# A graph kernel's bucket-count row: read by DVE from an SBUF bf16 copy, with ACT making the copy and clearing the PSUM row

**Trace summary.** How to read it: one execution, slowest core, us unless ns; L and a number is a source line. 1 busy time by engine, 2 the same in 40 slices (tenths; PEclk the granted TensorE clock), 3 DMA queues, 4 the chain that set the end, 5 groups by cost and what they waited for, 6 DMA issues and landing times.

```text
span 1429.5 us, 24254 instructions
## 1 busy us (share of the span) xinstructions
PE 1172.4 (82%) x9944; PEld 874.9 (61%) x9944; DVE 787.9 (55%) x951; ACT 594.5 (42%) x2258; POOL 158.6 (11%) x163
## 2 busy tenths in 40 slices
PE   0236888888888787768579999999999999999993
PEld 0125576766676556556466667777666666666772
DVE  6589999999999999987360001221000033222333
ACT  4655878887888888647102000000000000022223
POOL 1121132322222222240000000000000000000000
PEclk9967988899999989989789999999999999999997
DMA  5543565666665454255335665558888888754430
GB/s 114 129 98 126 216 196 195 210 215 201 208 199 206 160 209 144 84 225 212 128 94 155 189 194 161 156 184 288 273 290 291 290 286 280 245 159 133 118 115 18
DMA packets 130967, 264.21 MB, mean 185 GB/s; under 512 B 18992, under 2 KB 77530, under 8 KB 127828
## 3 DMA queue, kind: packets, MB, share of 16 engines
q1 hardware_dynamic: 126494, 252.87, 53.0%
q10 hardware_dynamic: 4334, 9.39, 2.8%
HBM read 180.63 MB, written 81.60 MB: 183 GB/s over the span
## 4 chain that ended last, share of the span: by engine, by line
PE 49%; DVE 37%; ACT 6%; DMA 4%; issue 3%; SPq 1%; ACTq 0%; DVEq 0%
PE banks L790 40%; DVE arena L1043 8%; DVE arena L1041 8%; DVE arena L1009 5%; DVE arena L1074 3%; DVE arena L1005 2%; DMA arena<-in_edge_attr 2%; DMA xa<-in_x 2%; PE banks L804 1%; DVE arena L998 1%; PE banks L689 1%; DVE r_t L1000 1%; ACT arena L573 1%; DMA sim_sum<-arena 1%; ACT arena L481 1%
## 5 line engine op out<-in xcount | busy, mean ns | idle before, releaser
L790 PE MATMUL banks<-arena 125*128 125x375 bf16 (+3 forms) x2750 | 443.2, 320 | 14.2 <-ACT arena L573 14.2
L790 PEld LDWEIGHTS banks<-arena 125*128 125x128 bf16 (+1 forms) x2750 | 309.5, 113 | 143.5 <-ACT arena L573 20.4
L669 PE MATMUL banks<-arena 128*128 128x375 bf16 x650 | 219.1, 351 | 87.4 <-issue 30.9
L481 ACT CAST arena<-banks 128x750 bf16<-128x750 f32 (+1 forms) x225 | 167.6, 745 | 95.2 <-PE banks L672 81.5
L573 ACT COPY arena<-banks 128x375 f32<-128x375 f32 (+1 forms) x50 | 18.5, 423 | 385.6 <-PE banks L790 385.6
L672 PE MATMUL banks<-arena 128*128 128x125 bf16 x650 | 152.0, 234 | 0.0
L671 PE MATMUL banks<-arena 128*128 128x125 bf16 x650 | 151.9, 234 | 0.0
L647 PE MATMUL gx<-arena 125*128 125x364 bf16 x425 | 85.4, 362 | 76.5 <-DVE arena L1009 76.5
L1041 DVE TENSOR_TENSOR arena<-iota,countsT 128x4992 bf16<-128x4992 bf16 (+2 forms) x50 | 138.0, 2760 | 3.2 <-PE cnt L676 3.2
L1043 DVE TENSOR_TENSOR arena<-arena,countsT 128x4992 bf16<-128x4992 bf16 (+2 forms) x50 | 137.9, 2758 | 1.7
L790 PE MATMUL banks<-arena,xa 125*128 125x375 f32 x500 | 133.9, 426 | 4.2 <-ACT arena L573 4.2
(11 more groups left out here) (208 smaller groups left out, 1507.1 us busy)
## 6 DMA issues: line engine op xcount, KB each, us to landing
arena<-sim_sum SPq DMA_DIRECT2D x50, 1562.5 KB, 6.6
arena<-count_all SPq DMA_DIRECT2D x50, 781.2 KB, 4.5
sim_sum<-arena SPq DMA_DIRECT2D x50, 562.5 KB, 2.8
arena<-in_edge_attr SPq DMA_DIRECT2D x24, 952.0 KB
count_all<-arena SPq DMA_DIRECT2D x25, 781.2 KB, 4.3
count_ctrl<-arena SPq DMA_DIRECT2D x25, 781.2 KB, 5.9
arena<-count_ctrl SPq DMA_DIRECT2D x25, 781.2 KB, 4.5
sim_sum<-arena SPq DMA_DIRECT2D x25, 437.5 KB, 2.5
```

What stands on the lines that cost most here:

```text
L481: nc.scalar.copy(st_c[b % 2][:, :, lo:hi, :], ps[:, 0:hi - lo, B:3 * B].rearrange("p c (m n) -> p m c n", n=B)).then_inc(S["set_out"], 1)
L669: nc.tensor.matmul(to[:, 0:3 * B].rearrange("p (k n) -> p k n", n=B), hot[:, SRC, i, :], hot[:, HI:CTL + 1, i, 0:B], start=first, stop=Fal ...
L790: last = nc.tensor.matmul(acc[h][:, 0:HALF[h]].rearrange("p (b n) -> p b n", n=B), lhs, piece[:, lo:hi, r, :], start=(s == 0 and p3 == 0), ...
```

**Old kernel.**

| what | us |
|---|---|
| median of 3 runs | 1431.27 |
| the profiled execution, its own time | 1431.69 |
| its span | 1429.5 |
| PE busy over the span | 1172.4 (82%) |
| DVE busy | 787.9 (55%) |
| ACT busy | 594.5 (42%) |
| DVE's share of the chain that ended last | 37% |
| PE's share of that chain | 49% |

**Computes.**

```python
agg = jax.ops.segment_sum(x[src], dst, num_segments=x.shape[0])      # layer 0
msg = jnp.where((edge_types == 0)[:, None], m_data, m_ctrl)          # layer 1
agg = jax.ops.segment_sum(msg, dst, num_segments=X.shape[0])
...
# layer 2: messages weighted by a similarity of each edge's attribute row and a question vector
# layer 3: messages by W_msg and an edge type embedding, then a GRU cell
```

**Change tried.** ACT copies `tab` from PSUM to `tab_s` in SBUF as bf16, in one of two buffers, once the sums of the chunk are in (`table_done`), and then clears `tab` in PSUM. This stands in ACT's step behind the copies of the fields of the same chunk, and ahead of the eviction of the first five sets. DVE reads `tab_s` and no longer clears `tab`. Its multiply has the innermost dimension of four elements that its other one-hot operations have. PE waits for the clear (`tab_out`) ahead of `route`.

```diff
+        tab_s = sb("tab_s", [B, 2, KEYS], BF16)
...
@@ ACT, in each step, n = i + 1
+                if 0 <= n < NC:
+
+                    act.wait_ge(S["table_done"], n + 1)
+                    if n >= 2:
+                        act.wait_ge(S["rhs_ready"], n - 1)
+                    nc.scalar.copy(tab_s[:, n % 2, :], tab[0:B, :]).then_inc(S["tab_ready"], 1)
+                    act.wait_ge(S["tab_ready"], n + 1)
+                    nc.scalar.copy(tab, zrow[:, 0:KEYS]).then_inc(S["tab_out"], 1)
@@ PE, route(n)
                 pe.wait_ge(S["rhs_ready"], n + 1)
+                pe.wait_ge(S["tab_out"], n + 1)
@@ DVE, rank_chunk(c)
-                dve.wait_ge(S["table_done"], c + 1)
-                step(v.tensor_tensor(found[:, 0:w, :], one, tab[0:B, :].unsqueeze(1).to_broadcast([B, w, KEYS]), ALU.mult))
-                v.memset(tab, 0.0)
+                dve.wait_ge(S["tab_ready"], c + 1)
+                step(v.tensor_tensor(quads(found[:, 0:w, :], 4), quads(one, 4),
+                                     tab_s[:, c % 2, :].rearrange("p (a b) -> p a b", b=4).unsqueeze(1).to_broadcast([B, w, KEYS // 4, 4]), ALU.mult))
                 step(v.tensor_reduce(r1_t[:, 0:w], found[:, 0:w, :], AXX, ALU.add))
```

More of the change, by code:

```diff
@@ L249, in program @@
         nov_p = gx[0:1, 440:441]
-        names = """ld_edges ld_edges2 ld_x ld_w ld_q iota_done consts keys_done fields_done attr_dead square_done prod_done dots_done
+        names = """tab_ready tab_out ld_edges ld_edges2 ld_x ld_w ld_q iota_done consts keys_done fields_done attr_dead square_done prod_done dots_done
             norm_in norm_out recip_done sims_done fq_done oh_ready table_done ranked rhs_ready routed slots_read slots_out feat_done hot_all
```

**Outcome.** The kernel needs nearly the same time, 0.38% less.

The kernel after takes 1428.05 us (median of 9 runs, 1425.48 to 1428.71), beside 1432.32 us for the kernel before (9 runs, 1430.23 to 1436.51). The ratio is 0.9962, 95% interval 0.9949 to 0.9975: faster by 0.38%, some 5.4 us, where 12.3 us were forecast. The medians alone differ by 4.3 us. The profiled execution had a span of 1423.7 us, 5.8 us less than the 1429.5 us before; it is the fastest of the nine, so 5.8 us is rather the high end.

What follows compares the result with a forecast made beforehand. DVE was taken to bound the loop; a step saves 1.17 - 0.55 - 0.08 = 0.54 us, about 23 times, so 12.4 us, with ACT's work hidden. Forecast 1419.0 us, 8 chances in 10 for 1415.0 to 1425.5 us.

Steps and rivals of the forecast that it cites:

- DVE sets the pace of the loop: In the loop building the dense matrices, DVE is busy 98.39 of 100 us, so time leaving its step shortens the loop.
- The multiply and its gap come to 0.55 us: In DVE's step, the new bf16 multiply takes 0.53 us plus about 0.02 us of gap, replacing 1.17 us with the clear.
- The start of the reduce: In DVE's step, 0.08 us of the reduce's start was hidden behind the clear, and is taken off the saving.
- the count of steps: 24 full chunks and two short ones, the first few gaining nothing, taken as about 23 savings of 0.54 us.
- ACT's new work is hidden: On ACT, copy and clear add about 0.5 us a step, covered by 16 us idle in 100 and a 2.00 us wait.
- The loss through later evictions: ACT's copy delays evictions a microsecond beyond its idle time; about 0.4 us lost a step, about 1441 us; slower by over 0.2%: 0.03.
- The counts are there long before DVE asks: Between ACT and DVE: ACT's place for the copy is near 399.8 us, DVE's next multiply starts at 405.27 us.

**Why the prediction was wrong in its size.**

The main cause: the change puts DVE's count row at a late place in ACT's queue, and in the first three steps ACT reaches the copy long after DVE is free, because ahead of it in the queue stand waits for transfers and ACT's own work for later chunks. DVE then waits 21.7 us in three waits ahead of its multiply. By the start of chunk 3 that has cost 4.3 us. With the new way for the first three chunks alone the kernel took 1436.68 us beside 1432.94 us (ratio 1.0033, 1.0019 to 1.0047); with the whole change and only ACT's copy and clear moved forward in its queue for these chunks it took 1423.97 us (ratio 0.9935, 0.9922 to 0.9948), where the change as made has 0.9962 (0.9949 to 0.9975). With these chunks left in the old way, and the rest as in the change, it took 1425.48 us (ratio 0.9943, 0.9930 to 0.9956).

- **DVE sets the pace of the loop, so what leaves its step shortens the loop: right.** DVE is busy for 98.45 of 100 us after, 98.39 before. From chunk 3 to chunk 24 a step went from 23.68 to 23.22 us.
- **The multiply and its gap come to 0.55 us: right, 0.56 us measured.** The prediction took it from an operation on the same 884 elements with bf16 in SBUF. The instruction's own median duration went from 1068 to 611 ns. The Trainium skill, page "VectorE: DVE Perf Modes", section "The perf-mode tier table", has a `tensor_tensor` at twice the rate on bf16 in SBUF and at the single rate with an operand in PSUM; the traces agree, with 1068 ns for the 884 elements with the f32 row in PSUM and 611 ns with the bf16 row in SBUF. In its section "What auto-detection actually checks" the doubled rate of two-source operations needs every tensor to be 16-bit with step ±1; with the grouping by four taken away the multiply still took 0.61 us, which agrees too. No run tells the type of the row from its memory.
- **The start of the reduce, 0.08 us of it hidden behind the clear: mis-sized.** The 0.08 us stood on no row. The reduce held the chain for 0.94 us behind the clear, and holds it for 1.09 us straight behind the multiply, 0.15 us more. So a step saves 1.17 - 0.56 - 0.15 = 0.46 us and not 0.54 us. From chunk 3 to the last one the kernel gained 10.3 us, not 12.4 us; this term and the count of steps cost 2.1 us together.
- **ACT's new work is hidden, since it has 16 us of idle time in 100: right for a steady step.** A copy of 0.19 us and a clear of 0.21 us were added, and 1.85 us of idle time is still left behind them, where it was 2.00 us. The loss through later evictions, named as the strongest way to the other side, did not come: the steps from chunk 3 on got shorter by the full 0.46 us that DVE's chain had lost, and ACT's waits for PE ahead of its block evictions sum to 76.3 us from 100 to 660 us, 80.7 us before.
- **The counts are there long before DVE asks: this is the step that failed.** It was read from one steady step, where the copy is made near 399 us and DVE asks at 404 to 405 us, and it was taken to hold for all. The prediction allowed for the first steps only that they gain nothing. In them ACT is behind: for chunk 0 it waited 5.03 us for edge attributes, and for chunk 1 another 4.87 us for attributes and 5.51 us for the node features, and behind each wait come its squares, sums or casts (8.2 us for chunk 0 from the end of the wait to the field copies). Of DVE's 21.7 us of waiting, 6.7 us fell together with ACT's waits for transfers and the rest with ACT's own work; the transfer waits also made that work late, and no run takes the two apart. The field copies stand behind all this in ACT's queue, and the new copy behind the field copies. Before, DVE met ACT only at the operation that reads the field copies, and had done 2.5 us (chunk 0) and 4.0 us (chunk 1) of its own work, from the multiply to the lane compare, while ACT was still busy. Now this work starts after the wait: in chunk 1 the field multiply starts at 67.28 us instead of 63.02 us. The lateness goes round once more: PE routes chunk 1 later, ACT waits 5.97 us and not 2.56 us for it, and so the copy of chunk 2 is late as well, with DVE's multiply 6.99 us behind the kernel before; some of this comes back by chunk 3, as a wait of 2.5 us for ACT shrinks to 0.3 us.
- **The sum:** 12.4 us forecast, less 2.1 us for the size of a step's saving and less 4.3 us for the start, leaves 6.0 us; the span fell by 5.8 us, and the ratio in time says 5.4 us (3.6 to 7.3 us). The agreement is this close in one profiled execution of each kernel.

**What to carry to other kernels.**

When a read moves from the consumer's own engine to another engine's queue, look up that queue at the first steps as well as at a steady one: all waits and all work ahead of the new instruction become the consumer's. A consumer that has work to do before it needs the other engine fills a wait with it; a new wait ahead of that work takes this away. Place such a helper copy where its input is complete, ahead of instructions that wait for transfers or work for later steps.

**What was not expected.**

Taking away the clear of 0.10 us saved DVE nothing that can be seen. On the chain the clear and the gap ahead of it held 0.17 us, but with them gone the reduce on 884 elements held 0.15 us more, and a gap of 0.02 us stayed. What a step gained, 0.46 us, is what the multiply alone got shorter by (1068 to 611 ns). In DVE's timeline before the change the reduce starts 0.01 us after the clear, so the clear ran beside it:

```profile
122.27 0.10 DVE L999 MEMSET gx<- 128x52 f32 x1
122.28 1.02 DVE L1000 TENSOR_REDUCE r_t<-arena 125x17 f32<-125x884 bf16 x1
```

This is read from the traces; no run took away the clear alone. And the shorter multiply did not need the pattern of four that the kernel uses in its other one-hot operations: 0.61 us with it and without it.
